# A transformer layer on eight cores: eight staging buffers instead of six, V's results in four places, K's weights later

## The edit

`stage` has eight buffers of 128x512 float32 instead of six, taken in turn as 4, 5, 6, 7, 0, 1, 2, 3. All four loads of a group are issued in the group before it, in slots 1 to 4; before, two were issued there (slots 2 and 3) and two in the group itself (slots 0 and 1). The ring for the descriptors of dynamic DMAs has 4096 bytes instead of 8192, which is as much memory per partition as the two new buffers take. V's blocks 0 to 7 are staged in four places of a tile that is free then, blocks 8 to 15 in `vst` as before. The three loads of K's weights go with steps 4, 7 and 10 instead of 4, 6 and 8, each behind the load of x of the step after (5, 8 and 11).

```diff
@@ slots(g) @@
-            if j < 2:
-                s.append(("pre", g, 2 + j))
-            elif j < 4:
-                s.append(("pre", g + 1, j - 2))
+            if 1 <= j < 5:
+                s.append(("pre", g + 1, j - 1))
@@ plan @@
-        if u in (4, 6, 8):
-            add("load", u // 2 - 2)
+        if u in (4, 7, 10):
+            add("load", u // 3 - 1)
@@ build_program @@
-                   dynamic_dma_scratch_size=8192)
+                   dynamic_dma_scratch_size=4096)
-    NL, NS, OWNER, turn = [0] * 6, [0] * 6, {}, 0
+    NL, NS, OWNER, turn = [0] * 8, [0] * 8, {}, 0
-                b = (4, 5, 0, 1, 2, 3)[turn % 6]
+                b = (4, 5, 6, 7, 0, 1, 2, 3)[turn % 8]
-        stage = sb("stage", [128, 6, 512], F32)
+        stage = sb("stage", [128, 8, 512], F32)
+        def v_stage(u):
+            if u < 8:
+                return XF[:, 2, u % 4, :], l_vs[u % 4], u // 4
+            return vst[:], l_vs[4], u - 8
+        def v_stored(e):
+            for i in range(5):
+                e.wait_ge(l_vs[i], 32 if i < 4 else 128)
@@ vector, xform @@
                     if q == 4:
                         v.wait_ge(l_kp, 32)
+                        for i in range(4):
+                            v.wait_ge(l_vs[i], 32)
@@ scalar, vout @@
-                    if u:
-                        s.wait_ge(l_vs, 16 * u)
-                    s.activation(vst[:], psv[:], AF.Copy).then_inc(a_v, 1)
+                    place, stored, times = v_stage(u)
+                    if times:
+                        s.wait_ge(stored, 16 * times)
+                    s.activation(place, psv[:], AF.Copy).then_inc(a_v, 1)
@@ gpsimd, load @@
-                        u = 2 * g + 4
+                        u = 3 * g + 5
                         g_.wait_ge(l_x[u % 3], 16 * (u // 3 + 1))
@@ gpsimd, vout @@
-                    g_.dma_start(vs[:, blk, :], vst[:]).then_inc(l_vs, 16)
+                    place, stored, _ = v_stage(u)
+                    g_.dma_start(vs[:, blk, :], place).then_inc(stored, 16)
@@ sync, pre @@
-                    if gr.kind == "down" and 4 * gr.k + i in (2, 3, 4, 5):
+                    if gr.kind == "down" and gr.k == 1:
                         u = LAST_UP[(gr.pair, gr.c)]
-                        y.wait_ge(v_out, XV[u] + (0 if gr.k == 0 else 4))
+                        y.wait_ge(v_out, XV[u] + 4)
```

More of the change, by code:

```diff
@@ L398, in build_program @@
         l_x, l_w, l_wv = sems("l_x", 3), sems("l_w", 3), sem("l_wv")
-        l_vs, l_ks, l_xs = sem("l_vs"), sems("l_ks", 4), sem("l_xs")
+        l_vs, l_ks, l_xs = sems("l_vs", 5), sems("l_ks", 4), sem("l_xs")
         l_tab, l_k, l_v = sem("l_tab"), sems("l_k", 2), sems("l_v", 2)
         l_xf, l_of = sems("l_xf", 4), [sems("l_of%d_" % p, 4) for p in range(2)]
-        l_pre, l_st = sems("l_pre", 6), sems("l_st", 6)
+        l_pre, l_st = sems("l_pre", 8), sems("l_st", 8)
         l_t1, l_t2, l_t3, l_rb = sem("l_t1"), sem("l_t2"), sem("l_t3"), sem("l_rb")
@@ L1027, in scalar @@
                             s.wait_ge(p_v, 16)
-                            s.wait_ge(l_vs, 256)
+                            v_stored(s)
                         s.activation(rbt[rb_i][64:128, :], ps[i][0:64, :], AF.Copy)
@@ L1179, in gpsimd @@
                         g_.wait_ge(a_apply, 16)
-                        g_.wait_ge(l_vs, 256)
+                        v_stored(g_)
                         g_.memset(ones_f[:], 1.0).then_inc(g_set, 1)
@@ L1243, in sync @@
                             y.wait_ge(l_ks[q], 32)
-                        y.wait_ge(l_vs, 256)
+                        v_stored(y)
                         y.wait_ge(p_v, 16)
@@ L1309, in sync @@
                                 ao[:]).then_inc(l_ao, 16)
-            for q in range(6):
+            for q in range(8):
                 y.wait_ge(l_st[q], 16 * ALL_STORES[q])
```

## The computation

```python
def reference(x, W_q, W_k, W_v, W_o, w_gate, w_up, w_down, s_gate, s_up, s_down):
    # x [8, 2048, 2048], 16 heads of 128, 4 key/value heads, hidden 8192, int8 ffn weights
    xn = _layernorm(x)
    # attention
    Q, K, V = xn @ W_q, xn @ W_k, xn @ W_v       # split in heads
    Qr, Kr = _apply_rope(Q), _apply_rope(tile(K))
    weights = softmax(Qr @ Kr.T / sqrt(128))
    attn = (weights @ tile(V)) @ W_o
    # feed-forward
    gate = silu((xn @ w_gate) * s_gate)
    up = (xn @ w_up) * s_up
    ffn = ((gate * up) @ w_down) * s_down
    return x + attn + ffn
```

## Baseline

| what | value |
|---|---|
| time, median of 3 (range) | 3554.48 us (3552.18 to 3555.62) |
| the profiled execution: time, span of its slowest core (6) | 3572.12 us, 3570.6 us |
| span and granted TensorE clock, core 0 / core 6 | 3508.4 us, 0.992 / 3570.6 us, 0.985 |
| TensorE / VectorE / ScalarE / GpSimd busy, core 6 | 95% / 70% / 35% / 25% |
| DMA, core 6 | 475 MB, mean 133 GB/s |
| TensorE idle behind VectorE's L809 and L813 on core 0 | 15.1 us and 5.5 us |
| loads into `stage` (280 blocks), issue to landing, median | 5.7 us |

### One profiled run, no edit

One profiled execution on the slowest core, in us unless ns is written; L12 is line 12 of the kernel. 1 busy time (PEld: TensorE's weight loads), 2 busy tenths in 40 slices (PEclk: granted clock), 3 DMA queues, 4 the chain that ended last, 5 costly groups with the idle time before them and its releaser, 6 DMA issues.

```text
span 3570.6 us, 60321 instructions; the slowest of 8 cores (3508.4 to 3570.6 us)
## 1 busy us (share of the span) xinstructions
PE 3390.6 (95%) x15522; PEld 1502.6 (42%) x15522; DVE 2483.0 (70%) x3802; ACT 1240.1 (35%) x1942; POOL 884.9 (25%) x825
## 2 busy tenths in 40 slices
PE   4789999899999999999899999999999999999899
PEld 2334444344444444444343444444444444444344
DVE  5567776667767776777667776677766776676676
ACT  4433433343334332433002443334433434344100
POOL 1242421233203230332002332123311332033200
PEclk9999999999999999999999999999999999999999
DMA  8342257635662238423764226732275225722556
GB/s 212 112 138 76 81 144 193 127 104 116 177 173 83 88 116 213 113 81 96 231 206 143 79 82 154 190 96 73 82 200 157 79 82 139 209 74 87 163 175 181
DMA packets 176557, 475.25 MB, mean 133 GB/s; under 512 B 51200, under 2 KB 59408, under 8 KB 142704
## 3 DMA queue, kind: packets, MB, share of 16 engines
q0 software_dynamic: 36048, 258.08, 23.7%
q1 hardware_dynamic: 138464, 200.73, 22.1%
q10 hardware_dynamic: 1728, 12.58, 1.0%
HBM read 311.70 MB, written 98.83 MB: 115 GB/s over the span
## 4 chain that ended last, share of the span: by engine, by line
PE 79%; DMA 9%; DVE 4%; issue 3%; ACT 2%; SPq 1%; POOL 1%; DVEq 0%; ACTq 0%; POOLq 0%
PE ps L564 67%; PE psv L629 6%; PE pss L615 5%; DMA outT<-stage 2%; DMA rec_scr<-rT 2%; DMA v_scr<-vst 1%; DMA stage<-outT 1%; PE psv L599 1%; DMA xf<-of_scr 1%; SPq L1308 1%; DVE wsm L764 1%; PE pss L636 1%; DMA x_t<-x_nat 1%; DMA tot_scr<-rb 1%; ACT rope_b L1030 0%
## 5 line engine op out<-in xcount | busy, mean ns | idle before, releaser
L1067 ACT ACTIVATE ex<-pss,biasq 128x512 bf16<-128x512 f32 x1024 | 701.4, 685 | 1142.4 <-PE pss L615 1108.3
L564 PE MATMUL ps<-xf,wpl 128*128 128x512 bf16 x3648 | 850.7, 381 | 5.8 <-DVE ps L796 5.2
L564 PE MATMUL ps<-ff,wpl 128*128 128x512 bf16 x3648 | 845.4, 380 | 1.0 <-DVE ps L796 0.8
L564 PE MATMUL ps<-ff,wsm 128*128 128x512 bf16 x2736 | 644.8, 384 | 33.5 <-DVE stage L809 28.0
L564 PE MATMUL ps<-xf,wsm 128*128 128x512 bf16 x2736 | 644.8, 383 | 33.4 <-DVE stage L809 12.5
L564 PEld LDWEIGHTS ps<-xf,wpl 128*128 128x128 bf16 x3648 | 354.6, 98 | 440.9 <-issue 26.1
L564 PEld LDWEIGHTS ps<-ff,wpl 128*128 128x128 bf16 x3648 | 353.6, 98 | 431.7 <-issue 14.0
L764 DVE TENSOR_TENSOR wsm<-wpl 128x1024 bf16<-128x1024 bf16 x684 | 496.4, 726 | 0.0
L564 PEld LDWEIGHTS ps<-ff,wsm 128*128 128x128 bf16 x2736 | 265.8, 99 | 365.5 <-issue 60.0
L564 PEld LDWEIGHTS ps<-xf,wsm 128*128 128x128 bf16 x2736 | 265.2, 98 | 365.5 <-issue 60.6
L779 DVE TENSOR_TENSOR scr<-ps,scr 128x512 f32<-128x512 f32 x228 | 157.5, 691 | 373.7 <-PE ps L564 373.7
(11 more groups left out here) (106 smaller groups left out, 2144.5 us busy)
## 6 DMA issues: line engine op xcount, KB each, us to landing
outT<-stage SPq DMA_DIRECT2D x280, 256.0 KB, 6.0
wpl<-wg POOLq DMA_DIRECT2D x64, 1024.0 KB, 5.1
wpl<-wu POOLq DMA_DIRECT2D x64, 1024.0 KB, 5.0
wpl<-wd POOLq DMA_DIRECT2D x64, 1024.0 KB, 6.8
stage<-outT SPq DMA_DIRECT2D x216, 256.0 KB, 5.7
x_t<-x_nat SPq DMA_DIRECT2D x16, 1024.0 KB, 11.4
wpl<-wq POOLq DMA_DIRECT2D x16, 1024.0 KB, 9.1
rb<-rec_scr SPq DMA_DIRECT2D x64, 256.0 KB, 4.4
```

What stands on the lines that cost most here:

```text
L564: mm = t.matmul(ps[b][:], stationary(g, j, d), src[:, f, d, :], start=(j < 3 and d == 0), stop=(d == 7), skip_group_check=True)
L1067: s.activation(ex[:, n % 8, :], pss[e % 2][:], AF.Exp, bias=biasq[:, jq % 2, q:q + 1], scale=INV_SQRT_HD).then_inc(a_s, 1)
```

## A guess before measuring

TensorE was taken as the bound (95% busy), so only its stops could be won: 30 + 10 = 40 us, taken as 34 us, giving 3520 us. Range: 8 in 10 between 3492 and 3550 us.

## Measured

About level: a run takes 0.47% less time than it did.

| | kernel before | changed kernel |
|---|---|---|
| median of the runs beside each other | 3555.05 us | 3541.01 us |
| ratio, 95% interval | | 0.9953 [0.9936, 0.9971] |
| profiled execution, slowest core | 3572.12 us, core 6 | 3540.22 us, core 2 |
| mean span of the eight cores in it | 3538.4 us | 3525.4 us |

Medians here are over all runs; the ratios leave disturbed runs out, so where the two disagree the ratio counts. The kernel became 0.47% faster, about 17 us by the ratio, where 34 us were forecast.

What follows compares the result with a forecast made beforehand.

Steps and rivals of the forecast that it cites:

- Two staging buffers more and loads a group ahead: VectorE's staging: loads asked some ten slots ahead instead of six for blocks 2 and 3, against 43.1 us of load waits.
- TensorE's 54.4 us behind VectorE's operations on `stage`: TensorE's stops on the slowest core behind VectorE's stage operations: most would go, counted as 30 us.
- The way to the slower side: Six phase changes at 11.4 us each, plus weight loads delayed by the halved ring: 3570 us; slower by over 0.2%, chance 0.09.
- TensorE's 54.4 us as the pool to win from: Slowest core's stops behind stage operations, 40.5 + 9.0 + 4.9 us, taken as winnable; core 0 lost only 20.6 us.
- V and K, 10 us: First 185 us: of TensorE's 26.9 us behind ScalarE's V copies, plus moving a K load, 10 us gained.
- The smaller ring at nothing: Descriptor ring of 4096 bytes: no cost, since GpSimd waits there and has room.
- The sum: Whole kernel: 30 us from staging plus 10 us from V and K, 40 us gained.
- The step from 40 to 34 us: Whole kernel: gain lowered to 34 us because another core becomes the slowest when this one gains.

Runs made afterwards that it cites:

- The staging part alone: Kernel before with eight staging buffers, loads a group ahead and the ring of 4096 bytes, V and K as before: 3535.08 us, ratio 0.9959.
- V's and K's part: Kernel before with only V's four staging places and K's loads at steps 4, 7 and 10; six buffers, ring of 8192 bytes: 3543.4 us, ratio 0.9967.

## Review

### Why the prediction was half right

The direction was right, the size was not: a gain of 34 us was forecast, to 3520 us, and the measured one is about 17 us by the ratio and 14 us by the medians (3541.0 against 3555.05 us, ratio 0.9953 [0.9936, 0.9971]). The main cause is that the first gates of each phase had to wait for the last stores of the down phase before it. With eight buffers those stores lie in the four buffers that the gates use as work space. A kernel with the whole change in which the gates' work space alternates between the two halves, so that this never happens, took 3515.1 us, ratio 0.9886 [0.9854, 0.9918]: the gates' waits, and the lower clock after the stops that they made, held back about 26 us by the times and 24 us by the ratios.

- **Two staging buffers more and loads a group ahead remove VectorE's waits for blocks.** Right: from 50.1 us to 3.9 us, mean over the cores.
- **That removes most of TensorE's 54.4 us behind VectorE's operations on `stage`, and is worth 30 us net.** This is the step that failed, a term that left out its own cost. The gates' waits for stores rose from 7.2 to 20.4 us on VectorE and from 0 to 15.2 us on ScalarE (means over the cores), and everything behind the first gate became only 5.5 us shorter in the mean of the profiled executions. On the core with the 54.4 us, 25.4 us remained. The staging part alone gave about 15 us (ratio 0.9959 [0.993, 0.9988]); on top of V's and K's part (3543.4 us alone) it gave 2.4 us as it was (3541.0 us) and 28.3 us without the gates' waits (3515.1 us).
- **The way to the slower side.** The prediction said that the last of the 32 blocks would lie in the gates' buffers with fewer slots to land. It kept this out of its sum, as the way to a slower kernel at 11.4 us each of six times together with a costly ring. The mechanism was right. The collision follows from the ring starting at buffer 4 in each down phase and from 32 being a multiple of 8, and so it comes at every change of phase within a half of the tokens. Its price was smaller: 9.9, 4.5 and 6.0 us of TensorE at the first three changes on the slowest core and nothing at the later three. It belonged in the likeliest sum. How large the term should have been the runs bound only roughly: TensorE's waits around the first three changes were 17.0 us in the mean of the cores (13.2 in a second execution), against 9.4 in the kernel before and 3.6 with alternating work space.
- **The clock was in no term.** After the longest of these stops TensorE worked on at half the clock for a while: on the slowest core it stopped at 634.4 us, began again at 643.2 us, and had a granted clock of 0.50 from 642 to 646 us. Of the 25 us (mean over the cores) between the changed kernel and the one with alternating work space, some 6 us are estimated to be this.
- **TensorE's 54.4 us as the pool to win from.** They came from the core that lost most; the mean of the cores was 36.4 us. And 14.1 us of them, one wait, was no wait for a staging load: VectorE stood 15.0 us for the attention output to come back from memory, and the down operation behind it was late. The change could not remove that.
- **V and K, 10 us.** Right in size: the first gate started 7.5 us earlier in the mean, and this part alone gave a ratio of 0.9967 [0.9942, 0.9993], about 12 us. TensorE's wait for V's copies fell from 26.9 to 15.1 us on the core that was the slowest, and its busy time between 50 and 110 us rose from 43.2 to 48.1 us, with the DMA engines 90% busy. The waits behind 110 us, which were expected to stay since V's blocks 8 to 15 keep one buffer, fell there from 12.2 to 6.4 us.
- **The smaller ring at nothing.** Not contradicted: alone it gave 1.0013 [0.9978, 1.0049], with 45 us more of idle time on GpSimd that no other engine is seen to wait for. A cost of up to 0.5% isn't excluded.
- **The sum.** 30 + 10 = 40 us is what the kernel without the gates' waits reached, 3555 - 3515.1 = 40 us. That agreement is partly luck: the 30 us were taken from one core's rows, and the kernel without the gates' waits also lost stops that the kernel before already had, and regained clock, which no term held. The step from 40 to 34 us, for another core becoming the slowest, was a guess and no sum.

What stays open is whether V and K's part lengthens the gates' waits. They were 12.5 us on VectorE and 9.5 us on ScalarE with the staging part alone, and 18.7 and 11.9 us in a second execution of the changed kernel. TensorE's waits at the first three phase changes point the same way: 9.0 us with the staging part alone, 17.0 and 13.2 us in two executions of the changed kernel. Without V and K's part, alternating work space gave 0.9906 [0.9871, 0.9941] on another chip, and all of TensorE's waits in its profile were no shorter than with the staging part alone (62.2 us each), while those at the phase changes were (4.4 us).

### What to carry to other kernels

When a ring of buffers has a second user, count where the ring stands when that user comes: a number of buffers that divides the number of blocks puts the newest stores every time in the same place, and if the second user works there, the slack won on loads is paid back on stores; let the user alternate between the halves, or choose another start. Before a wait is counted as gain, follow it one step back: what VectorE's operation itself waited for, and whether the engine was held by another item in its order. Count, too, what TensorE does right after a stop: here it went on at half the clock. And compare all cores: the worst core's waits (54.4 us here) say little about what the slowest core gains, where the mean is 36.4 us.

### What the runs showed of the hardware

Stores of 256 KB that land in a median of 5.6 to 6.2 us on the cores of the changed kernel took up to 21.6 us on core 2 between 600 and 645 us, where key, value and weight transfers run together; the longest of the whole run took 25.6 us, on core 3. Such stores were there before (medians 5.2 to 6.3 us, the longest 25.7 us); what changed is who waits for them. The products of a group started 2.16 us apart there, so the four slots of slack behind the last store are some 9 us, one and a half times the median landing, and six slots are 13 us: the typical store lands in time either way, and the slow ones set the wait.

The reload of the attention output, 4 MB on every core at about the same moment, held core 3 of the changed kernel between 1680 and 1700 us at this rate:

```profile
1680.00:1700.00 20.00, 20.00 (x95) 9.06 (x93) 13.96 (x21) 1.19 (x2) 6.43 (x6) 1.00 0.99 316
```

VectorE's wait for it went from 4.5 us on that core to 15.1 us, and in the mean of the cores, both halves together, from 11.1 to 14.9 us, though nothing in the change touches it. It was 14.3 us with the small ring alone and 12.3 us with alternating work space, so these means do not show that the change lengthened it. The Trainium skill, HBM Reference, Specifications (TRN2), says that the two cores of a pair share an HBM domain, at about 358 GB/s for each when both stream. The 316 GB/s at a DMA share of 0.99 lie a little below that; that it was the sharing that held the reload was not tried.

TensorE stopped at 634.4 us on core 2 of the changed kernel and began again at 643.2 us; the granted clock was 0.50, the lower of its two levels, from 642 to 646 us and 1.00 from 650 to 654 us. The kernel with alternating work space had no stop in that stretch, and its clock stayed at 1.00.

Halving the ring for dynamic descriptors alone raised GpSimd's unexplained idle time before weight loads from about 25 us to 67 to 73 us on every core, from 230 us on. The Trainium skill, DMA: Bandwidth & Descriptors, SWDGE vs HWDGE vs iDMA, places the rings of GpSimd's DMAs in a carved-out part of SBUF. By that, the ring's size is a price paid in buffer memory; how full the ring was, no run here shows.
